# Another order of steps on four engines, a flag read in mid-program and no barrier at the end, in a four-layer graph network kernel

## The chip, the cores and the metric

The kernel runs on all 8 cores of one Trainium2 chip, with no traffic between them. Each core computes 8 of the 64 graphs. The metric is the device time in microseconds of the slowest core, as the median of several executions. A core has five engines with a program each, which run in order and meet only at semaphores: TensorE (PE, matmuls), VectorE (DVE), ScalarE (ACT), GpSimd (POOL) and SyncE (SP, which here issues DMAs).

## The reference

Four graph layers over `x` (64 graphs, 128 nodes, 64 features) and a 0/1 adjacency `adj`, each followed by a layer norm over the sum with its input:

```
x = layernorm(x + L0(x, adj))    # PNA: mean, max, min, std over neighbours, times 3 degree scalers, then a matmul
x = layernorm(x + L1(x, adj))    # adj @ (x @ W) + bias
x = layernorm(x + L2(x, adj))    # adj thinned where a node has over 10 neighbours; weighted sum of the quartiles
                                 # of the neighbours' features; then an MLP 64-128-64
x = layernorm(x + L3(x, adj))    # (adj + I) @ x / row sum
```

The neighbourhoods are small, so maximum and quantiles are taken over at most 13 and 11 slots. Inputs with larger ones take a general path, which these inputs don't.

## The kernel before

A core's 8 graphs are handled in two turns of four, turn 0 and turn 1, which are independent. The work is cut into some hundred named steps. A string for each engine writes out by hand in which order it takes them: `g0:1-0@1` is step `g0` with arguments 1 and 0, of turn 1. A step waits for the semaphores of its inputs, so an engine that waits in one step holds back all that stand behind it. The steps that matter here, in the order of a turn:

- `gt`, `cd`, `ne`, `sk`, `dr` (VectorE, and GpSimd for `sk`): sort keys of the nodes, and which links are dropped in L2. `dr` needs `sk` of its turn. `rs` sums the adjacency rows, which come by a DMA of their own (`adjR`). `ws` sums the weights, which GpSimd's `wc` centres; behind `wc` GpSimd does `odd` (which counts inputs out of the ordinary into `excess`) and then `sk@1`.
- `va`, `rk2`, `so2`, `cr`, `ptr` (TensorE, each with a step of ScalarE behind it): keys of the thinned adjacency and the permutation.
- `ng` (VectorE) makes the negative parts without which the slot gathers `g0` (TensorE, 8 fills of a turn, through two PSUM banks `ring` that ScalarE empties with `e0`) can't start; `tr` (VectorE) takes the maxima of the slots.
- `mt`, `ya`, `ymx`, `yb` and for turn 1 `yc` (TensorE): L0's output; `n0q`, `rt:0`, `nx:0`: its norm, `x1`. `b1`, `b2x`, `b2`, `n1q`, `rt:1`, `nx:1`: L1 and its norm, `x2`. `r1` and `r2` split `x2` in three bf16 parts.
- `g2` (TensorE, 4 fills through `ring`, emptied by `e2`): the neighbours' features gathered by slot, from `x2`. `so` (VectorE): a sorting network of 66 minima and maxima over the slots, `so:lo-hi` its steps from lo to hi. `wr` (TensorE) makes weights in `ring`, `wg` (VectorE) multiplies them in, `ax` (TensorE) sums, `o2e` empties.
- `c2`, `c3`, `c4`, and `c2e`, `y2e` (ScalarE): the MLP; `n2q`, `rt:2`, `nx:2`: norm, `x3`; `c6`, `n3q`, `ep`, `rt:3`, `nx:3`: L3 and its norm, `xo`, which SyncE stores.
- `kw` and `wu` are fillers: matmuls whose result nobody reads (two of 512 columns, and one). `c4x` and `b2x` write a bias and the residual into PSUM.
- `ck` (TensorE and VectorE) turns `excess` into the integer `overi`, which says whether the general path is needed.

All five programs stand in one block, which ends with a barrier of the engines. Behind it every engine loads `overi` into a register and branches over the general path.

Of the kernel before, what the change touches and what calls it, by code (L numbers as in the profile page):

```python
# [158 lines left out]
class Turn:  # L159
# [13 lines left out]
    wu:0@0 wu:1@0 wu:2@0 wu:3@0 wu:4@0 wu:5@0 wu:6@0 kc@0 rk@0 wu:7@0 wu:8@0 wu:9@0 wu:10@0 lv@0 rk@1 wu:11@0  # L173
    wu:12@0 qp@0 kc@1 wu:13@0 qp@1 so1@0 q1@0 q1@1 q2@0 q2@1 va@0 ss@0 rk2@0 ss@1 g0:0-0@0 so2@0 g0:0-1@0 g0:1-0@0
    g0:1-1@0 cr@0 lv@1 g0:2-0@0 ptr@0 g0:2-1@0 wp@0 so1@1 mt@0 g0:3-0@0 g0:3-1@0 ya:0@0 ymx:0@0 g0:0-0@1 ya:1@0
    yb:0@0 ymx:1@0 g0:0-1@1 mt@1 yb:1@0 va@1 g0:1-0@1 g0:1-1@1 ya:0@1 rk2@1 g0:2-0@1 g0:2-1@1 b1@0 so2@1 b2x@0
    b2@0 g0:3-0@1 cr@1 ya:1@1 ptr@1 g0:3-1@1 c4x@0 ymx:0@1 g2:0@0 yb:0@1 ymx:1@1 g2:1@0 yb:1@1 yc:0@1 kw:0@0
    kw:1@0 yc:1@1 kw:2@0 kw:3@0 kw:4@0 kw:5@0 kw:6@0 b1@1 kw:7@0 b2x@1 b2@1 kw:8@0 kw:9@0 kw:10@0 kw:11@0 kw:12@0
    kw:13@0 kw:14@0 kw:15@0 g2:0@1 g2:1@1 kw:16@0 kw:17@0 kw:18@0 kw:19@0 kw:0@1 kw:1@1 kw:2@1 kw:3@1 kw:4@1
    kw:5@1 kw:6@1 kw:7@1 wr:0@0 wr:1@0 kw:8@1 kw:9@1 kw:10@1 wr:2@0 wr:0@1 b3@0 kw:11@1 kw:12@1 ax:0@0 kw:13@1  # L180
    b3@1 ax:1@0 kw:14@1 kw:15@1 ax:2@0 kw:16@1 kw:17@1 kw:18@1 kw:19@1 wr:1@1 c2@0 wr:2@1 ax:0@1 ax:1@1 ax:2@1
    c3@0 c2@1 c4@0 c3@1 c4x@1 c4@1 c6@0 c6@1 ck@0"""
SCALAR_ORDER = """
    tb@0 rke@0 rke@1 qo@0 qo@1 pm@0 k1@0 pl@0 pm@1 pl@1 vt@0 lg@0 ac@0 rk2e@0 asq@0 e0:0-0@0 k2@0 e0:0-1@0 rl@0
    e0:1-0@0 e0:1-1@0 sg@0 sd@0 e0:2-0@0 e0:2-1@0 bx@0 mts@0 k1@1 e0:3-0@0 e0:3-1@0 pte@0 yme:0@0 ac@1 asq@1 rl@1
    sd@1 yse:0@0 yme:1@0 e0:0-0@1 e0:0-1@1 yse:1@0 mts@1 vt@1 n0q@0 rt:0@0 e0:1-0@1 e0:1-1@1 rk2e@1 e0:2-0@1
    e0:2-1@1 b1e@0 k2@1 n1q@0 sg@1 e0:3-0@1 rt:1@0 pte@1 e0:3-1@1 yme:0@1 e2:0@0 yse:0@1 yme:1@1 e2:1@0 yse:1@1
    n0q@1 rt:0@1 b1e@1 n1q@1 rt:1@1 e2:0@1 e2:1@1 o2e@0 c2e@0 o2e@1 y2e@0 c2e@1 n2q@0 rt:2@0 y2e@1 n2q@1 rt:2@1
    n3q@0 rt:3@0 n3q@1 rt:3@1"""
VECTOR_ORDER = """  # L190
    bz@0 nb@0 gt@0 cd@0 ne@0 ol@0 nb@1 bs@0 la@0 pl@0 P@0 fl@0 ws@0 gt@1 ne@1 ol@1 rs@0 dr@0 rs@1 ng@0 f1@0 em@0
    h0:0-13@0 f2@0 we@0 f3@0 s2@0 h2:0-3@0 cd@1 ng@1 la@1 fl@1 pl@1 P@1 tr:0-0-4@0 em@1 tr:0-4-10@0 h0:0-4@1
    tr:1-0-10@0 h0:4-13@1 we@1 h2:3-11@0 dr@1 za:0@0 za:1@0 zb:0@0 zb:1@0 nx:0@0 tr:0-0-10@1 s2@1 h2:0-11@1 nx:1@0
    r1@0 r2@0 tr:1-0-10@1 so:0-18@0 nx:0@1 so:18-36@0 nx:1@1 r1@1 so:36-42@0 r2@1 so:42-66@0 so:0-24@1 wg:0@0
    wg:1@0 so:24-30@1 wg:2@0 so:30-66@1 wg:0@1 wg:1@1 wg:2@1 nx:2@0 nx:2@1 ep@0 nx:3@0 ep@1 nx:3@1 ck@0"""
# [1568 lines left out]
```

## Time and profile before

| | |
|---|---|
| time, median of 3 runs (lowest to highest) | 108.56 us (107.8 to 109.12) |
| the profiled execution: its own time, its span (slowest core) | 109.3 us, 107.6 us |
| spans of the 8 cores | 103.7 to 107.6 us |
| busy on the slowest core | PE 91.3 us, DVE 73.7, ACT 48.2, POOL 29.0 |

The span runs from the first to the last instruction of a core. All durations below are from that one execution, mostly of core 0, the slowest. Busy TensorE time includes the fillers, so that its share doesn't say how much of it is needed.

### The profile page before, as it was taken

How to read it: one execution, taken by the hardware profiler on the slowest of the kernel's cores; microseconds unless marked ns; L12 is line 12 of the kernel's file. 1: busy time of each engine (PE TensorE's matmuls, PEld its weight loads, DVE VectorE, ACT ScalarE, POOL GpSimd, SP SyncE). 2: the span in 40 equal slices, each digit the busy share in tenths (PEclk: the TensorE clock that was granted, in tenths of full speed). 3: DMA queues.
4: the chain of work that ended last, by engine and by line, in shares of the span. 5: the costliest groups of instructions: out<-in, count | busy, mean ns of one | idle time of the engine just before them, and what ended most of it. 6: DMA issues, size and time to landing. Idle time of an engine off the chain costs nothing.

```text
span 107.6 us, 2006 instructions; the slowest of 8 cores (103.7 to 107.6 us)
## 1 busy us (share of the span) xinstructions
PE 91.3 (85%) x620; PEld 61.9 (58%) x620; DVE 73.7 (68%) x333; ACT 48.2 (45%) x164; POOL 29.0 (27%) x77
## 2 busy tenths in 40 slices
...
DMA packets 2021, 3.06 MB, mean 28 GB/s; under 512 B 499, under 2 KB 1398, under 8 KB 2006
## 3 DMA queue, kind: packets, MB, share of 16 engines
...
q8 instruction: 6, 0.10, 0.4%
...
## 4 chain that ended last, share of the span: by engine, by line
PE 68%; DMA 10%; DVE 8%; SPq 3%; ACT 3%; issue 1%; DVEq 0%
PE pna L467 20%; PE ring L464 15%; DMA adjR<-adj_rows_dram 10%; PE rest L464 9%; PE adj L464 6%; PE adj L467 5%; PE rest L467 4%; PE ring L467 4%; PE pna L464 3%; DVE hot L1501 3%; ACT sq L974 2%; DVE slot L1501 1%; DVE drop L1348 1%; DVE drop L1345 1%; PE pna L591 1%
## 5 line engine op out<-in xcount | busy, mean ns | idle before, releaser
L467 PE MATMUL pna<-constb 128*128 128x512 bf16 x80 | 18.9, 379 | 0.0
L467 PEld LDWEIGHTS pna<-constb 128*128 128x128 bf16 x80 | 7.6, 100 | 8.0 <-issue 0.5
L1501 DVE TENSOR_TENSOR hot<-slot 128x32 f32<-128x32 f32 (+5 forms) x34 | 9.0, 299 | 3.8 <-ACT slot L1013 3.8
L464 PE MATMUL ring<-hot,parts 128*128 128x512 bf16 (+1 forms) x48 | 11.5, 350 | 0.0
L1409 DVE TENSOR_TENSOR slot<-slot 128x32 f32<-128x32 f32 (+5 forms) x36 | 8.5, 287 | 0.8 <-ACT slot L950 0.4
L1465 DVE RECIPROCAL st<-st 128x4 f32<-128x4 f32 x8 | 1.4, 177 | 11.1 <-ACT st L1044 11.1
L950 ACT ACTIVATE slot<-ring 128x512 f32<-128x512 f32 (+1 forms) x16 | 7.8, 517 | 1.7 <-PE ring L464 1.5
L1501 DVE TENSOR_TENSOR slot<-slot 128x32 f32<-128x32 f32 (+5 forms) x34 | 8.4, 275 | 0.0
L1008 ACT ACTIVATE x2T<-rest 128x256 f32<-128x256 f32 x2 | 0.8, 385 | 15.5 <-PE rest L464 15.5
L467 PE MATMUL ring<-all_zero 128*128 128x512 bf16 x14 | 6.7, 629 | 1.0 <-DVE all_zero L1291 1.0
L1170 POOL TENSOR_TENSOR adjD<-constf,rows 128x512 f32<-128x512 f32 x2 | 2.1, 1041 | 16.9 <-DVEq L1435 16.9
L1013 ACT ACTIVATE slot<-ring 128x384 f32<-128x384 f32 (+1 forms) x8 | 4.1, 508 | 5.6 <-PE ring L464 5.5
L464 PEld LDWEIGHTS ring<-hot,parts 128*128 128x128 bf16 x48 | 4.9, 101 | 3.0 <-issue 0.4
L1362 DVE TENSOR_SCALAR hot<-key 128x64 bf16<-128x64 bf16 (+5 forms) x26 | 5.2, 277 | 0.9 <-ACT key L867 0.7
L1501 DVE TENSOR_TENSOR hot<-hot 128x32 f32<-128x32 f32 (+5 forms) x24 | 5.7, 264 | 0.0
L1501 DVE TENSOR_TENSOR slot<-hot 128x32 f32<-128x32 f32 (+5 forms) x22 | 5.3, 264 | 0.0
L467 PE MATMUL ring<-emp,rowsel 128*128 128x384 bf16 (+1 forms) x16 | 5.3, 329 | 0.0
L974 ACT ACTIVATE sq<-adj 128x64 f32<-128x64 f32 x16 | 3.4, 224 | 2.9 <-PE adj L464 2.7
L863 ACT ACTIVATE rankT<-rest,constf 128x512 bf16<-128x512 f32 x2 | 1.4, 688 | 6.2 <-DMA constf<-consts_f_dram 3.6
L464 PE MATMUL rest<-slot,constf 128*128 128x256 f32 (+2 forms) x20 | 4.1, 321 | 0.0
L464 PE MATMUL ring<-hot,rest 128*64 128x384 bf16 (+1 forms) x32 | 4.1, 334 | 0.0
L467 PE MATMUL pna<-QQ,adjT 128*128 128x128 f32 x16 | 4.0, 434 | 0.0
...
## 6 DMA issues: line engine op xcount, KB each, us to landing
...
```

Of the source, the lines that this page charges most:

```text
L464: return nc.tensor.matmul(*a, start=False, stop=True, skip_group_check=True, **k)
L467: return nc.tensor.matmul(*a, start=True, stop=True, skip_group_check=True, **k)
L591: last = nc.tensor.transpose(cols(PQ[t.b], g), m3[t.b][:, g, 0:2, :].rearrange("p k d -> p (k d)"), ident)
L863: A(flat(rankT[t.b][:, :, :]), PZ[t.b][:, :], ACT.Relu, bias=not_member).then_inc(s["rank"], 1)
L950: A(slot0[t.b][:, graph_of(k), lo:hi], ring[fill_at["g0", t.n, 2 * k + j][0]][:, 0:hi - lo], ACT.Copy).then_inc(s["slot0"], 1)
L974: last = A(sq[t.b][:, g, :], z[:, g, :], ACT.Square, accum_out=st[t.b][:, 0, g:g + 1])
L1013: A(slot2[t.b][:, c, lo:hi], ring[fill_at["g2", t.n, 2 * c + j][0]][:, 0:hi - lo], ACT.Copy).then_inc(s["slot2"], 1)
L1170: own(V.tensor_tensor(adjD[t.b][:, :, :], to_graphs(ident), rows[:, DEN1, t.graphs].unsqueeze(2).broadcast_to([128, G, N]), ALU.mult))
L1362: V.tensor_scalar(hot[t.b][:, :, OFF0[k]:OFF0[k] + CAP0[k]], key1[t.b][:, :, 0:CAP0[k]], k + 1.0, None, ALU.is_equal).then_inc(s["hot0"], 1)
L1409: mark((what, t.n, h), V.tensor_tensor(dst, dst, src, ALU.max))
L1465: own(V.reciprocal(st[t.b][:, 0, :], st[t.b][:, 1, :]))
L1501: mark(("sort", t.n, k), V.tensor_tensor(low if is_min else wire(t, b, 1 - sb_, width), low, high, ALU.min if is_min else ALU.max))
```

## The change

The order strings of TensorE, ScalarE and VectorE are new, and cut in two: what stands in `..._LAST` comes behind the read of the flag. `ck` moves from the very end to the place behind `b2x@1` on TensorE and behind `so:48-66@0` on VectorE, and writes into a free column of turn 1's bank. Then each engine waits for `over_c`, loads `overi`, and goes on with its last part. The block with its barrier is gone. TensorE's branch is announced by a hint beforehand. Fillers: 20 `kw` of each turn become 5 and 9; 14 `wu` at the start become 18, and 14 more stand in the tail. GpSimd's order is unchanged.

```diff
 TENSOR_ORDER = """
...
+    yc:0@1 kw:0@0 yc:1@1 kw:1@0 kw:2@0 kw:3@0 kw:4@0 b1@1 b2x@1 ck@1 b2@1"""
+TENSOR_LAST = """
+    c4x@0 g2:0@1 g2:1@1 wr:0@0 kw:0@1 wr:1@0 b3@0 c4x@1 ax:0@0 wr:2@0 kw:1@1 kw:2@1 kw:3@1 kw:4@1 ax:1@0 kw:5@1
+    kw:6@1 kw:7@1 ax:2@0 b3@1 c2@0 wr:0@1 kw:8@1 c3@0 wr:1@1 c4@0 kw:9@1 wr:2@1 ax:0@1 ax:1@1 ax:2@1 wu:18@0 wu:19@0
+    c2@1 c6@0 wu:20@0 wu:21@0 c3@1 wu:22@0 wu:23@0 c4@1 wu:24@0 wu:25@0 wu:26@0 wu:27@0 wu:28@0 wu:29@0 wu:30@0
+    wu:31@0 c6@1"""
...
+SCALAR_LAST = """
+    c2e@0 y2e@0 n2q@0 o2e@1 rt:2@0 c2e@1 n3q@0 y2e@1 n2q@1 rt:2@1 rt:3@0 n3q@1 rt:3@1"""
...
+VECTOR_LAST = """
+    nx:2@0 ep@0 nx:2@1 nx:3@0 ep@1 nx:3@1"""
...
                 pe.wait_ge(over_a, 1)
-                pe.wait_ge(s["xo"], given(t))
-                new(PQ[t.b][0:1, 0:1], excess[:, 3:4], ones_f).then_inc(over_b, 1)
+                pe.wait_ge(s["x1"], given(t))
+                add(PA[t.b][0:1, 511:512], excess[:, 3:4], ones_f).then_inc(over_b, 1)
...
-        with nc.Block() as block:
...
+        run(VECTOR_ORDER, dve_part)
+        run(TENSOR_ORDER, pe_part)
+        run(SCALAR_ORDER, act_part)
+        run(GPSIMD_ORDER, pool_part)
...
+        for engine in (nc.sync, nc.scalar, nc.gpsimd, nc.vector, nc.tensor):
+            engine.wait_ge(over_c, 1)
         any_over = nc.values_load(overi[0:1, 0:1], min_val=0, max_val=8192)
-        with nc.If(any_over > 0):
+
+        run(VECTOR_LAST, dve_part)
+        near_end(nc.tensor)
+        run(TENSOR_LAST, pe_part)
+        run(SCALAR_LAST, act_part)
+        for n in range(TURNS):
+            store(nc.sync, Turn(n))
+
+        for engine in (nc.sync, nc.scalar, nc.gpsimd, nc.vector):
+            engine.br_cond(any_over < 1, "finish", "general")
+        nc.tensor.br_cond(any_over < 1, "finish", "general").branch_hint(far[nc.tensor])
...
+        nc.switch_bb("finish")
+        nc.sync.wait_ge(stored, 16 * TURNS)
```

The new strings move steps as follows. A row is a line, an operation, output<-inputs, shape, and the semaphores waited for.

VectorE around `ng@1` (the row that writes `parts0_1`), before. `level_at`, `filled`, `placed` are early steps of turn 1:

```order
L1373 TENSOR_SCALAR hot2_0<-key2_0 128x4x128 [waits key2]
L1373 TENSOR_SCALAR hot2_0<-key2_0 128x4x128 x2
L1255 COPY counts<-adj1 128x4 [waits count_ps]
L1379 TENSOR_SCALAR parts0_1<-parts0_1 128x12x64 [waits p0c]
L1265 TENSOR_TENSOR level_at_1<-adj1,own_level_1 128x60 [waits chain_dve,level_ps]
L1283 COPY filled<-adj1 56x1 [waits made,level_ps]
L1271 TENSOR_REDUCE placed_1<-level_at_1 128x4 [waits chain_dve]
```

and now, with the two halves of `dr@1` (`drop`) ahead of it:

```order
L1353 TENSOR_SCALAR drop_1<-near_1,skp_1 128x128 [waits skips,chain_dve]
L1353 TENSOR_SCALAR drop_1<-near_1,skp_1 128x128 x3
L1356 SCALAR_TENSOR_TENSOR drop_1<-near_1,skp_1,drop_1 128x128 [waits chain_dve] x4
L1370 TENSOR_SCALAR hot_1<-key1_1 128x4x16 [waits key1]
L1370 TENSOR_SCALAR hot_1<-key1_1 128x4x16
L1387 TENSOR_SCALAR parts0_1<-parts0_1 128x12x64 [waits p0c]
L1405 TENSOR_TENSOR m3_1<-m3_1,sq_1 128x4x64 [waits asq]
```

`ng@1` has moved from a place ahead of turn 0's maxima to behind `dr@1`, which waits for `skips`, the result of GpSimd's `sk@1`.

TensorE behind turn 1's L1 matmul (`adj1<-bdw,AxT_1`, step `b2@1`), before:

```order
L467 MATMUL adj1<-bias_part,ones_row 128x256 [waits x1]
L464 MATMUL adj1<-x1_1,constf 128x256
L464 MATMUL adj1<-bdw,AxT_1 128x128 [waits AxT]
L464 MATMUL adj1<-bdw,AxT_1 128x128
L467 MATMUL pna0<-constb 128x512 [waits x1]
L467 MATMUL pna0<-constb 128x512
```

and, behind six more such pairs of fillers:

```order
L467 MATMUL pna0<-constb 128x512 [waits x1]
L467 MATMUL pna0<-constb 128x512
L467 MATMUL ring0<-sgnT_1,table 128x128 [waits table_in,slot2,padded,sgnT]
L464 MATMUL ring0<-sgnT_1,table 128x128
L464 MATMUL ring0<-hot2_1,x2_1 64x384 [waits x2,hot2]
```

and now (`constf,excess` is `ck@1`, `adj0<-x2_0` is `c4x@0`, `ring0<-sgnT_1` begins `g2:0@1`):

```order
L475 MATMUL adj1<-bias_part,ones_row 128x256 [waits x1]
L472 MATMUL adj1<-x1_1,constf 128x256
L472 MATMUL adj1<-constf,excess 1x1 [waits x1,over_a]
L472 MATMUL adj1<-bdw,AxT_1 128x128 [waits AxT]
L472 MATMUL adj1<-bdw,AxT_1 128x128
L1624 TENSOR_LOAD overi [waits over_c]
L340 BRANCH_PREFETCH_HINT
L475 MATMUL adj0<-bias_part,ones_row 128x256 [waits x2]
L472 MATMUL adj0<-x2_0,constf 128x256
L475 MATMUL ring0<-sgnT_1,table 128x128 [waits table_in,slot2,padded,sgnT]
L472 MATMUL ring0<-sgnT_1,table 128x128
```

The fillers ahead of turn 1's gather `g2` are gone, and a wait for `over_c` and a register load stand there.

VectorE at the end of turn 0's sort (`slot2_0`, `hot2_0` are its two sides), before:

```order
L1501 TENSOR_TENSOR hot2_0<-hot2_0 128x2x48 [waits chain_dve]
L1501 TENSOR_TENSOR slot2_0<-slot2_0 128x2x128 [waits chain_dve]
L1501 TENSOR_TENSOR hot2_0<-hot2_0,slot2_0 128x2x96 [waits chain_dve]
L1501 TENSOR_TENSOR slot2_0<-slot2_0,hot2_0 128x2x16 [waits chain_dve]
L1501 TENSOR_TENSOR hot2_1<-slot2_1 128x2x16 [waits slot2]
L1501 TENSOR_TENSOR hot2_1<-slot2_1 128x2x16
L1501 TENSOR_TENSOR slot2_1<-slot2_1 128x2x16
L1501 TENSOR_TENSOR hot2_1<-slot2_1 128x2x16
```

and now:

```order
L1509 TENSOR_TENSOR hot2_0<-hot2_0 128x2x48 [waits chain_dve]
L1509 TENSOR_TENSOR slot2_0<-slot2_0 128x2x128 [waits chain_dve]
L1509 TENSOR_TENSOR hot2_0<-hot2_0,slot2_0 128x2x96 [waits chain_dve]
L1509 TENSOR_TENSOR slot2_0<-slot2_0,hot2_0 128x2x16 [waits chain_dve]
L1536 CAST overi<-adj1 1x1 [waits over_b]
L1520 TENSOR_TENSOR slot2_0<-slot2_0,ring0 128x2x128 [waits w_ps,chain_dve]
L1520 TENSOR_TENSOR hot2_0<-hot2_0,ring0 128x2x128
L1509 TENSOR_TENSOR hot2_1<-slot2_1 128x2x16 [waits slot2]
```

The flag is written when turn 0's sort is done, and the first weighting of turn 0 (which waits for `w_ps`, from `wr:0@0`) stands ahead of turn 1's sort.

## Rows read from the trace of the kernel before

**Rows 1.** Spans of two cores.

```profile
core 0: 107.6 us, clock 0.929
...
core 4: 106.8 us, clock 0.956
```

**Rows 2.** Core 0, line 1603, the end of the first block (durations in ns).

```profile
L1603 SPq COMPARE_BRANCH  x1: 33/33/33, 103.0 to 103.0; - x1
```

**Rows 3.** Core 0, line 1626, the load of `overi` (ns).

```profile
L1626 PEldq TENSOR_LOAD <-overi x1: 488/488/488, 103.4 to 103.4; - x1
```

**Rows 4.** Core 0, the branch behind it (ns).

```profile
bacc.py:44 PEldq COMPARE_BRANCH  x1: 3598/3598/3598, 104.0 to 104.0; - x1
bacc.py:44 SPq COMPARE_BRANCH  x1: 50/50/50, 104.2 to 104.2; - x1
```

**Rows 5.** Timeline of core 0, the last `xo` (start us, us, engine, line, operation).

```profile
100.80 0.42 DVE L1470 TENSOR_TENSOR xo<-pna,st 128x256 f32<-128x256 f32 x1
...
101.25 0.34 SPq L443 DMA_DIRECT2D out_dram<-xo  x1
```

**Rows 6.** Timeline, VectorE, core 0 (first row) and core 4.

```profile
15.07 0.69 DVE L1288 TENSOR_REDUCE counts<-adjR 128x4 f32<-128x512 f32 x1 [1.14 <-DMA adjR<-adj_rows_dram]
...
14.33 0.73 DVE L1345 TENSOR_SCALAR drop<-near,skp 128x128 bf16<-128x128 bf16 x4
14.98 1.13 DVE L1348 SCALAR_TENSOR_TENSOR drop<-near,skp,drop 128x128 bf16<-128x128 bf16 x4
```

**Rows 7.** Timeline of GpSimd, core 4.

```profile
21.83 0.47 POOL L1112 TENSOR_SCALAR rawmean<-rawmean 128x8 f32<-128x8 f32 x1 [0.29 <-POOL bias_part L1151]
...
36.03 0.24 POOL L1142 TENSOR_SCALAR skp<-skp 128x8 f32<-128x8 f32 x1
```

**Rows 8.** Waits of core 0 (engine, line <- releaser: us in total, times, longest).

```profile
POOL odd_case L1190 <- DVE filled L1283: 3.1, 1, 3.1
```

**Rows 9.** Timeline of core 0, VectorE and TensorE.

```profile
26.49 0.35 DVE L1379 TENSOR_SCALAR parts<-parts 128x768 bf16<-128x768 bf16 x1
...
34.19 0.33 PE L467 MATMUL ring<-emp,rowsel 128*128 128x384 bf16 x1
```

**Rows 10.** Chain of waits of core 0 (start us, us, what).

```profile
35.17 0.33 PE rest L467 x2
35.49 1.12 PE rest L464 x8
36.61 0.65 PE pna L464 x4
37.26 0.65 PE adj L467 x4
...
50.22 0.43 PE adj L464 x2
```

**Rows 11.** Timeline of VectorE in the sorts, core 0 (three rows) and core 4.

```profile
56.85 1.24 DVE L1501 TENSOR_TENSOR hot<-slot 128x32 f32<-128x32 f32 x2 [3.78 <-ACT slot L1013]
...
71.90 0.18 DVE L1501 TENSOR_TENSOR slot<-slot,hot 128x32 f32<-128x32 f32 x1
...
88.24 0.41 DVE L1512 TENSOR_TENSOR slot<-slot,ring 128x64 f32<-128x64 f32 x3
...
55.49 1.24 DVE L1501 TENSOR_TENSOR hot<-slot 128x32 f32<-128x32 f32 x2 [3.78 <-ACT slot L1013]
```

**Rows 12.** Timeline of TensorE, core 0.

```profile
67.11 0.10 PEld L467 LDWEIGHTS ring<-sgnT,table 128*128 128x128 bf16 x1
...
70.98 5.35 PE L467 MATMUL pna<-constb 128*128 128x512 bf16 x24
```

**Rows 13.** Stretches of core 7 (start:end length, busy us of each engine, PEclk, DMA).

```profile
4.00:7.00 3.00, 0.00 (x0) 0.00 (x0) 0.36 (x3) 0.00 (x0) 0.50 (x3) 1.00 0.79 144
...
8.00:13.00 5.00, 4.61 (x25) 2.81 (x26) 3.56 (x12) 1.38 (x2) 4.02 (x14) 0.50 0.99 300
```

**Rows 14.** Timeline of TensorE in the tail, core 0.

```profile
95.86 1.06 PE L467 MATMUL pna<-x,adjD 128*128 128x64 f32 x8
```

More of the change, by code:

```diff
@@ L172 @@
 TENSOR_ORDER = """
[L173 to L182, printed above, removed]
@@ L183 @@
-SCALAR_ORDER = """
[L184 to L189, printed above, removed]
@@ L190 @@
[L190 to L195 removed]
+    wu:0@0 wu:1@0 wu:2@0 wu:3@0 wu:4@0 wu:5@0 wu:6@0 wu:7@0 wu:8@0 wu:9@0 wu:10@0 wu:11@0 rk@0 wu:12@0 kc@0 wu:13@0
@@ new lines @@
+    wu:14@0 wu:15@0 lv@0 qp@0 wu:16@0 kc@1 qp@1 so1@0 q1@0 wu:17@0 rk@1 q1@1 q2@0 va@0 ss@0 rk2@0 lv@1 g0:0-0@0
+    so2@0 g0:0-1@0 q2@1 g0:1-0@0 g0:1-1@0 cr@0 g0:2-0@0 g0:2-1@0 ptr@0 so1@1 g0:3-0@0 g0:3-1@0 wp@0 mt@0 ss@1
+    ymx:0@0 ya:0@0 yb:0@0 ymx:1@0 ya:1@0 yb:1@0 g0:0-0@1 g0:0-1@1 va@1 g0:1-0@1 g0:1-1@1 mt@1 g0:2-0@1 rk2@1 b1@0
+    so2@1 g0:2-1@1 b2x@0 b2@0 cr@1 ya:0@1 ptr@1 g0:3-0@1 ymx:0@1 g0:3-1@1 g2:0@0 g2:1@0 ymx:1@1 yb:0@1 ya:1@1 yb:1@1
+    yc:0@1 kw:0@0 yc:1@1 kw:1@0 kw:2@0 kw:3@0 kw:4@0 b1@1 b2x@1 ck@1 b2@1"""
@@ L329, in adj_kernel, with near_end @@
         steps, ends = plan_sort()
+        far = {}
+        def near_end(engine):
+            far[engine] = engine.mark_branch_hint_location()
         C = G * D
@@ L437, in adj_kernel @@
                      wr=count_fill("w", len(WFILLS), "weighed"))
-        run(TENSOR_ORDER, {n: noted.get(n, lambda t, *which: None) for n, _, _ in parse(TENSOR_ORDER)})
+        run(TENSOR_ORDER + TENSOR_LAST, {n: noted.get(n, lambda t, *which: None) for n, _, _ in parse(TENSOR_ORDER + TENSOR_LAST)})
         def store(sp, t):
```

46 lines of the change are left out of this document (26 added, 20 removed).

## The prediction

> **What bounds the kernel now.** I read four views in this order: the spans of the cores, the timeline of the end, the chain of waits, and the timelines of VectorE and TensorE in the sorts. The span is set by core 0, 107.6 us; core 4, with a late start of another kind, needs 106.8 [rows 1]. All sums below start from core 0's span.
>
> The end first. The last `xo` is ready at 101.22 (100.80 + 0.42), its store is issued at 101.25 [rows 5], and SyncE sees it landed at 103.0 [rows 2]. Only then come the barrier, the register load of 0.49 us [rows 3] and the branch, which takes TensorE 3.60 us and SyncE 0.05 [rows 4]: 104.0 + 3.6 = 107.6, the span. So 4.6 us lie behind the landing, in which nothing is computed.
>
> Ahead of that there are two long stretches. In the first, up to about 56 us, the chain of waits runs over TensorE row after row [rows 9]: what counts is the TensorE work ahead of turn 0's sort and what it must wait for. In the second, from 56.85 to 88.65 (88.24 + 0.41) on core 0, VectorE sorts and weights without a gap: turn 0's sort from 56.85 to 72.0, turn 1's and all weights behind it in 16.65 [rows 11]. TensorE has already made turn 1's slots (67.11 to 70.98) under turn 0's sort [rows 12]; its fillers look like work on the chain and are not what VectorE waits for. Then 12.6 us of tail from 88.65 to 101.22.
>
> **The end (-4.6).** The load and the branch now come earlier or beside other work. SyncE issues the last store, branches (0.05) and waits for the landing, which was the time 103.0. TensorE branches behind `c6@1`, some 2.1 us ahead of `xo`; even at 3.60 us without help from the hint it is through 1.5 us behind `xo`, under the 1.8 of the store. So the span ends with the landing: 107.6 - 103.0 = 4.6. That is the surest term; if SyncE's branch cost what TensorE's costs, 101.3 + 0.35 + 3.6 = 105.2 would be the end, and 2.2 of it would be lost.
>
> **Turn 0's way to its sort (-0.7 to -3.1, taken -2.4).** `dr@0` no longer stands behind `rs@0`, so that core 0's wait of 1.14 for the adjacency rows, and the sum of 0.69, leave the chain [rows 6]. But `ng@1` now stands behind `dr@1`, and `dr@1` behind GpSimd's `sk@1`; GpSimd's order is the old one. On core 4 GpSimd is busy without a gap from 21.83 until `skp` is done at 36.3 [rows 7], and its start there hangs on the sum of the weights, `ws`, which has moved back on VectorE and comes at about the same time. Then `dr@1` takes 0.73 + 1.13 [rows 6], two masks and `ng@1` about 0.5 (`ng@1` itself 0.35 [rows 9]): the first gather of turn 1 can start at about 38.8. TensorE reached it at 34.19 on core 0 before [rows 9], and by then will have done more: it waits there, with nothing queued but turn 1's work.
>
> From that gather to the start of the sort it was 56.85 - 34.19 = 22.65. Out of this stretch go the rest of turn 0's L0 output, now done ahead: `ya` 0.33 + 1.12, two `yb` of 0.65, `ymx` 0.65, together 3.4; and `ya`, `yb`, `ymx` of turn 1 and `c4x@0`, now done behind: 1.45 + 0.65 + 0.65 + 0.55 = 3.3 [rows 10]. That leaves 16.0. ScalarE's evictions in it are nearly as long, so I count on nothing better. Core 4: 38.8 + 16.0 = 54.8 against 55.49 [rows 11], 0.7 earlier. Core 0: GpSimd had a hole of 3.1 us in front of `odd`, waiting for `filled`, which now comes earlier [rows 8], while `ws` comes later; of the 3.1 I take 1 as won. With 37.75 + 16.0 = 53.75 its sort starts 3.1 earlier. The slowest core lies between; -2.4, nearer to core 0, since the span I start from is core 0's.
>
> **Turn 0's sort (+0.8).** Five masks of turn 1's `h2` come into it (about 0.5), and `nx:0@1` waits a little, 0 to 0.6, because `ymx:1@1` and `ya:1@1` now stand ahead of `yc@1`. The range is 0.5 to 1.1.
>
> **The wait for the flag (+5.4 to +8.4, taken +6.9).** This is the term against the change. Before, turn 1's `g2` ran under turn 0's sort. Now TensorE stops behind `b2@1` until VectorE has done the whole of `so:48-66@0` and `ck@1`, since `over_c` comes from there. Behind the stop are queued `c4x@0`, both `g2@1`, and `wr:0@0`; and VectorE's next step, `wg:0@0`, waits for `wr:0@0`, with all of turn 1's sort behind it. So VectorE stands idle for: the register load 0.49 [rows 3], `c4x@0` 0.54 [rows 10], `g2@1` 3.87 (67.11 to 70.98), four matmuls of 256 columns for `wr:0@0` 0.43 (a filler of 512 takes 0.22) [rows 12], and two hand-overs: 5.4. Nothing covers it.
>
> On top comes the clock. TensorE will have stood idle for more than 6 us by my times (`b2@1` is done some 9 us after the sort starts, `ck@1` comes 16 us after it). On core 7 TensorE had no work from 4 to 7, and from 8 to 13 its matmuls ran at a granted clock of 0.50, 1.2 GHz, though it was busy for 4.6 of the 5 us [rows 13]. So `c4x@0` and the beginning of `g2@1` will run at half speed: the 4.9 us of matmuls grow by 1.5 if the full clock is back 3 us after the restart, by 3 if it takes 6. Core 7 was already back after 13 to 14, about 7 us after the fall; the fall here would come some 3 us into the idle time, so that 3 us of half clock are left. 5.4 + 1.5 = 6.9.
>
> **The tail (-1.0).** `c3@0` and `c4@0`, each in the form of `c6` with 1.06 us [rows 14], no longer stand between turn 1's steps; `c6@0`, with two fillers, now stands ahead of `c3@1` and covers `c2e@1`'s 0.7. Net between -1.5 and +0.5 of 12.6; I take -1.0. The fillers in the tail lie in waits for ScalarE. Turn 1's sort itself and the weights keep their 16.65.
>
> **Sum.** -4.6 - 2.4 + 0.8 + 6.9 - 1.0 = -0.3: a span of 107.3. The profiled execution took 109.3, 1.7 over its span, and lay 0.74 over the median of the runs: 107.3 + 1.7 - 0.74 = 108.3 us.
>
> **Rivals.** *Faster: the clock holds and turn 0 wins its share.* If TensorE's clock is not halved at the restart, the wait costs 5.4; with core 0's gain of 3.1 and a tail of -1.3: -4.6 - 3.1 + 0.5 + 5.4 - 1.3 = -3.1, 105.5 us. For it: core 0's hole in GpSimd [rows 8] is real, and the wait for the adjacency rows goes [rows 6]. Against: core 7's row [rows 13].
>
> *Slower: TensorE starves at `ng@1`.* By my times TensorE is done with turn 0's L0 output at about 35.4 and waits until 38.8 for `ng@1`. That is as long as core 7's hole, so the clock can fall here too, and then 3 us of the gathers run at half speed, in a stretch where TensorE is the bound: 1.5 us. With core 4's gain of 0.7 the start becomes +0.8, and the sum -4.6 + 0.8 + 0.8 + 6.9 - 1.0 = +2.9, 111.5 us. It decides when `skp` of turn 1 comes later than about 36 on the slowest core; before, it came at 36.3 there and did no harm, because `ng@1` stood ahead of it [rows 7, 9]. The kernel gets slower by over 1% once turn 0's gain falls below about 1.0.
>
> *The end is not won.* SyncE's branch at 0.05 [rows 4] speaks against it. If its target has to be fetched, the 2.2 us above come back: 110.5 us. The Trainium skill's page "Runtime: NRT & Kernel Launch", section "Instruction fetch mechanics", says that a taken branch whose target isn't in the engine's instruction window must wait until the page is fetched by a DMA; by that rule TensorE's 3.60 us is such a fetch, and SyncE's program, which has little to jump over, would be spared as the trace shows it.
>
> **How the numbers follow.** Forecast 0.40 (107.2 to 109.5), the faster rival 0.33, the slower 0.22, the lost end 0.05. A measurement of this kernel tells about 1% from no change, 107.5 to 109.6. Faster by over 1%: the faster rival and the low edge of the forecast, 0.40; within 1%: 0.33; slower: 0.27. The range reaches to the bounds of the first two terms on either side, 105.0 to 111.2.
>
> **What would show it.** In the profile after: no instruction but SyncE's wait behind the last landing; a hole on VectorE of 5.4 to 8.4 us between its cast to `overi` and the first multiplication by `ring`, ended by TensorE; a granted clock of 0.50 at TensorE's register load; a hole on TensorE ahead of turn 1's first gather that ends with `parts`; turn 0's sort beginning at 53 to 55 us on the slowest core. I am wrong if turn 0's sort starts before 52, or if the hole on VectorE is under 5 us; and if the tail's fillers don't keep the clock up, its f32 matmuls take twice as long and 3 us and more are added.

## The result and the profile after

The changed kernel takes 115.67 us (median of 5 runs, 114.53 to 117.1) beside 108.92 us of the kernel before (107.8 to 110.18): a ratio of 1.060, with an interval of 1.048 to 1.072. It is slower by 6 per cent, and lies outside the range of 105.0 to 111.2. In some executions the cores of one die run at a lower clock and the time is longer (115.68 us beside 105.13 in experiment 4): medians are over all executions, ratios over those without it.

The profiled execution took 114.81 us, 1.7 over its span, as before. Spans of two of its cores:

```profile
core 0: 111.6 us, clock 0.923
...
core 4: 113.1 us, clock 0.894
```

Core 4 is now the slowest, and its span is 5.5 us longer than core 0's before [rows 1]; on six of the eight cores the clock is lower. All rows of after below are of core 4. First VectorE from the start of the sort to the end (start us, us, engine, line, operation, and idle time ahead of it with what ended it). They answer to [rows 11] and [rows 5]:

```profile
54.95 0.78 DVE L1509 TENSOR_TENSOR hot<-slot 128x32 f32<-128x32 f32 x2 [0.55 <-ACT slot L1023]
55.65 0.18 DVE L1509 TENSOR_TENSOR slot<-slot 128x32 f32<-128x32 f32 x1
55.75 1.26 DVE L1509 TENSOR_TENSOR hot<-slot 128x32 f32<-128x32 f32 x1
56.93 1.18 DVE L1509 TENSOR_TENSOR slot<-slot 128x32 f32<-128x32 f32 x2
58.03 2.06 DVE L1509 TENSOR_TENSOR hot<-slot 128x256 f32<-128x256 f32 x4
60.01 0.99 DVE L1509 TENSOR_TENSOR slot<-slot 128x256 f32<-128x256 f32 x4
...
69.46 0.18 DVE L1473 RECIPROCAL st<-st 128x4 f32<-128x4 f32 x1 [1.42 <-ACT st L1054]
...
74.44 0.14 DVE L1536 CAST overi<-adj 1x1 int32<-1x1 f32 x1
81.51 0.42 DVE L1520 TENSOR_TENSOR slot<-slot,ring 128x256 f32<-128x256 f32 x1 [6.93 <-PE ring L472]
...
97.78 0.41 DVE L1520 TENSOR_TENSOR slot<-slot,ring 128x64 f32<-128x64 f32 x3
...
110.23 0.42 DVE L1478 TENSOR_TENSOR xo<-pna,st 128x256 f32<-128x256 f32 x1
```

Three things are to be seen. The sort starts at 54.95, not at 56.85. Its first steps are slow: two of 32 columns (of four graphs each) take 0.78 us, one takes 1.26 where its neighbour takes 0.18, two take 1.18, and four of 256 columns take 2.06 where the next four take 0.99. And between the cast of the flag at 74.44 and the first multiplication by `ring` at 81.51 VectorE stands idle for 6.93 us. From there on it goes as before: 81.51 to 98.19 is 16.68, and the tail to 110.65 is 12.46, against 16.57 and 12.57.

GpSimd's timeline at the same time, on the same core:

```profile
54.54 1.04 POOL L1178 TENSOR_TENSOR adjD<-constf,rows 128x512 f32<-128x512 f32 x1 [19.19 <-DVEq L1443]
55.65 1.30 POOL L1180 TENSOR_TENSOR adjD<-adjD,adjT 128x512 f32<-128x512 f32 x1
56.92 1.03 POOL L1178 TENSOR_TENSOR adjD<-constf,rows 128x512 f32<-128x512 f32 x1
58.03 1.54 POOL L1180 TENSOR_TENSOR adjD<-adjD,adjT 128x512 f32<-128x512 f32 x1
```

These are the four wide steps of `ad`, which make the scaled adjacency `adjD` for `c6` in the tail. In the kernel before they stood here, on the same core (first and last of the four):

```profile
51.85 1.04 POOL L1170 TENSOR_TENSOR adjD<-constf,rows 128x512 f32<-128x512 f32 x1 [15.58 <-DVEq L1435]
...
55.31 1.27 POOL L1172 TENSOR_TENSOR adjD<-adjD,adjT 128x512 f32<-128x512 f32 x1
```

There VectorE had finished its maxima at 51.7 and was idle for 3.78 us until 55.49, waiting for ScalarE's last slots [rows 11]. `ad` ran in that idle time, and only its last step reached into the sort (55.31 + 1.27 = 56.58). In the changed order VectorE waits only 0.55 us there, and all four fall on the sort.

TensorE, the first gather of turn 1 (in answer to [rows 9]) and the surroundings of the flag (in answer to [rows 12]):

```profile
37.20 0.81 PE L472 MATMUL rest<-yms,PTf 128*128 128x192 f32 x4
37.85 0.33 PE L475 MATMUL ring<-emp,rowsel 128*128 128x384 bf16 x1
...
64.83 0.84 PE L475 MATMUL rest<-adjT,x 128*64 128x128 f32 x8 [2.82 <-DVE x L1476]
...
66.91 1.22 PE L472 MATMUL adj<-bdw,AxT 128*128 128x128 f32 x4
75.27 0.38 PE L475 MATMUL adj<-bias_part,ones_row 128*128 128x256 bf16 x1 [7.14 <-DVE overi L1536]
...
81.01 0.28 PE L475 MATMUL ring<-sgnT,table 128*128 128x256 bf16 x1
```

The gather follows at 37.85 directly upon turn 0's last product (37.20 + 0.81), so nothing starves on this core; on five others (1, 2, 3, 5, 6) TensorE waits 0.3 to 1.6 us there for `ng@1`, at a granted clock of 1.00. At 64.83 it begins turn 1's L1 (`b1@1`), after 2.82 us of waiting for `x1` from VectorE. Behind 68.1 TensorE stands still until the flag, and from 75.27 to the end of `wr:0@0` at 81.3 it takes 6.0 us for what VectorE waits for. The load of the flag into TensorE's register (ns, in answer to [rows 3]):

```profile
L1624 PEldq TENSOR_LOAD <-overi x1: 487/487/487, 74.6 to 74.6; - x1
```

The clock in two stretches of the same core (length, busy us of PE, PEld, DVE, ACT, POOL, then PEclk, the DMA share and GB/s), in answer to [rows 13]:

```profile
64.00:74.00 10.00, 3.30 (x17) 1.99 (x17) 8.44 (x47) 1.61 (x10) 0.00 (x0) 0.56 0.00 0
75.00:78.00 3.00, 2.73 (x15) 1.44 (x16) 0.00 (x0) 0.13 (x1) 0.00 (x0) 0.50 0.00 0
```

Behind the read TensorE runs at a granted clock of 0.50, 1.2 GHz. The waits, summed (engine, line <- releaser: us, times, longest):

```profile
PE adj L475 <- DVE overi L1536: 7.1, 1, 7.1
DVE slot L1520 <- PE ring L472: 6.9, 1, 6.9
...
SPq L1668 <- DMA out_dram<-xo: 1.9, 1, 1.9
```

Last the end, in answer to [rows 2, 4]: the branches (ns) and SyncE's wait for the stores.

```profile
L1634 DVEq COMPARE_BRANCH  x1: 72/72/72, 110.2 to 110.2; - x1
L1634 SPq COMPARE_BRANCH  x1: 45/45/45, 111.1 to 111.1; - x1
...
L1635 PEldq COMPARE_BRANCH  x1: 3710/3710/3710, 107.5 to 107.5; - x1
...
L1668 SPq EVENT_SEMAPHORE  x1: 17/17/17, 113.0 to 113.0; - x1
```

TensorE's branch takes 3.71 us and is over at 111.2, under the landing. The span ends with the landing at 113.0, 2.45 us behind the end of the last `xo`. Before, it was 6.38 (107.6 less 101.22).

### The profile page after: what moved, and what is told of

It reads as the page before. It is cut to its first block, busy times and chain, and to the rows that moved or that the text cites. A ratio compares the mean times of both kernels' runs of the same rounds, so it can differ in the third digit from the quotient of the medians.

```text
span 113.1 us, 1929 instructions; the slowest of 8 cores (110.0 to 113.1 us)
## 1 busy us (share of the span) xinstructions
PE 87.1 (77%) x584; PEld 58.4 (52%) x588; DVE 75.8 (67%) x333; ACT 47.5 (42%) x164; POOL 28.2 (25%) x77
## 4 chain that ended last, share of the span: by engine, by line
PE 39%; DVE 30%; ACT 12%; DMA 6%; POOL 5%; issue 5%; ACTq 0%; DVEq 0%; POOLq 0%
PE ring L472 11%; DVE hot L1509 10%; DVE slot L1509 7%; DMA biases_less<-biases_dram 6%; PE rest L472 6%; PE adj L472 5%; PE pna L475 5%; PE adj L475 4%; PE ring L475 4%; ACT sq L984 3%; PE rest L475 3%; PE pna L472 3%; ACT slot L960 2%; DVE slot L1417 2%; DVE x L1478 1%
## 5 line engine op out<-in xcount | busy, mean ns | idle before, releaser
L472 PE MATMUL ring<-hot,parts 128*128 128x328 bf16 (+1 forms) x45 | 11.5, 368 | 0.3 <-DVE hot L1370 0.2
L475 PE MATMUL ring<-all_zero 128*128 128x512 bf16 x32 | 10.8, 468 | 1.0 <-DVE all_zero L1299 1.0
L1509 DVE TENSOR_TENSOR hot<-slot 128x32 f32<-128x32 f32 (+5 forms) x34 | 10.7, 350 | 0.6 <-ACT slot L1023 0.6
L1417 DVE TENSOR_TENSOR slot<-slot 128x32 f32<-128x32 f32 (+5 forms) x36 | 8.8, 292 | 2.4 <-ACT slot L960 1.7
L1509 DVE TENSOR_TENSOR slot<-slot 128x32 f32<-128x32 f32 (+5 forms) x34 | 9.3, 302 | 0.0
L475 PE MATMUL pna<-constb 128*128 128x512 bf16 x30 | 7.6, 379 | 0.0
L1520 DVE TENSOR_TENSOR slot<-slot,ring 128x256 f32<-128x256 f32 (+2 forms) x10 | 2.5, 283 | 7.0 <-PE ring L472 6.9
L475 PE MATMUL adj<-bias_part,ones_row 128*128 128x256 bf16 x4 | 1.3, 334 | 7.1 <-DVE overi L1536 7.1
L475 PEld LDWEIGHTS ring<-all_zero 128*128 128x128 bf16 x32 | 3.6, 123 | 4.1 <-issue 2.1
L1381 DVE TENSOR_SCALAR hot<-key 128x512 bf16<-128x512 bf16 (+5 forms) x22 | 4.3, 237 | 0.9 <-ACT key L889 0.7
L1370 DVE TENSOR_SCALAR hot<-key 128x64 bf16<-128x64 bf16 (+5 forms) x26 | 4.5, 230 | 0.1
```

Of the source, the lines that this page charges most:

```text
L472: return nc.tensor.matmul(*a, start=False, stop=True, skip_group_check=True, **k)
L475: return nc.tensor.matmul(*a, start=True, stop=True, skip_group_check=True, **k)
L1370: V.tensor_scalar(hot[t.b][:, :, OFF0[k]:OFF0[k] + CAP0[k]], key1[t.b][:, :, 0:CAP0[k]], k + 1.0, None, ALU.is_equal).then_inc(s["hot0"], 1)
L1381: V.tensor_scalar(hot2[t.b][:, :, OFF2[k]:OFF2[k] + CAP2[k]], key2[t.b][:, :, 0:CAP2[k]], k + 1.0, None, ALU.is_equal).then_inc(s["hot2"], 1)
L1417: mark((what, t.n, h), V.tensor_tensor(dst, dst, src, ALU.max))
L1509: mark(("sort", t.n, k), V.tensor_tensor(low if is_min else wire(t, b, 1 - sb_, width), low, high, ALU.min if is_min else ALU.max))
```

## The experiments

Experiments that ran together share their runs of the kernel before, and a ratio is to those: 107.97 us for experiments 1 to 4, 108.87 for 5, 6, 7 and 9, 108.5 for 8 and 10 to 12.

**1. The flag read late.** The reads move behind every engine's last step:

```diff
-        for engine in (nc.sync, nc.scalar, nc.gpsimd, nc.vector, nc.tensor):
-            engine.wait_ge(over_c, 1)
-        any_over = nc.values_load(overi[0:1, 0:1], min_val=0, max_val=8192)
         run(VECTOR_LAST, dve_part)
...
             store(nc.sync, Turn(n))
+        for engine in (nc.sync, nc.scalar, nc.gpsimd, nc.vector, nc.tensor):
+            engine.wait_ge(over_c, 1)
+        any_over = nc.values_load(overi[0:1, 0:1], min_val=0, max_val=8192)
```

> The changed kernel with one thing moved: the five waits for the flag and its load into registers stand behind every engine's last step, just ahead of the branch, instead of between the two halves of the strings. Order, fillers and end are as in the change. Theory (the flag's wait makes the hole): VectorE's 6.93 us between the cast of the flag and the first multiplication by TensorE's weights fall under 1 us, since TensorE no longer stands still behind the flag, and the time falls by about 6.5 us, from 115.7 to about 109.2. Rival (the half clock and the few fillers make the hole): TensorE still runs the last sum of turn 1 and the first weights late and at 0.50 of its clock, at least 3 us of the hole stay, and the time is about 112.

Measured: 108.86 us beside 107.97, ratio 1.011 (1.003 to 1.019). VectorE on the slowest core, cast and first multiplication:

```profile
73.05 0.14 DVE L1536 CAST overi<-adj 1x1 int32<-1x1 f32 x1
74.55 0.42 DVE L1520 TENSOR_TENSOR slot<-slot,ring 128x256 f32<-128x256 f32 x1 [1.36 <-PE ring L472]
```

6.9 us of idle time have become 1.36, on the other cores 0.1 to 1.6. The hole was the queue behind the flag.

**2. GpSimd's wide steps moved into the hole.**

```diff
             def ad(t):
                 pool.wait_ge(s["mx"], 2 * TURNS)
                 pool.wait_ge(rows_ok, 1)
+                pool.wait_ge(over_c, 1)
```

> The changed kernel with one wait added on GpSimd: its four wide steps for the scaled adjacency (1.03, 1.30, 1.03 and 1.54 us, written for the last sums of the tail) wait for the flag, so they fall into VectorE's idle 6.93 us instead of the first steps of turn 0's sort. Theory (GpSimd's wide steps hold up VectorE's): the first nine steps of turn 0's sort take no longer than in their later repetitions (the stretches of 0.78, 1.26, 1.18 and 2.06 us become 0.28, 0.18, 0.28 and 0.99), which is 3.5 us; of these up to 0.8 us may come back as a longer wait for turn 1's root, so the time falls by 2.7 to 3.5 us, to about 112.6. Rival (the sort's first steps are slow by themselves, as code that is fetched): they stay as long as they are and so does the time, 115.7.

Measured: 112.59 us, ratio 1.043 (1.038 to 1.048), 1.7 points less than the change. The time is what the theory said, but the kernel before was 1 us faster beside it too, so the gain is smaller, some 1.8 us: VectorE now waits 0.99 us for the first of turn 1's two roots (`rt:0`, where it did not wait before), and the hole behind the flag grew to 7.8 us on the slowest core. VectorE's first sort steps on the slowest core, and GpSimd's first wide step:

```profile
53.63 0.29 DVE L1510 TENSOR_TENSOR hot<-slot 128x32 f32<-128x32 f32 x2 [0.55 <-ACT slot L1023]
53.84 0.18 DVE L1510 TENSOR_TENSOR slot<-slot 128x32 f32<-128x32 f32 x1
53.94 0.19 DVE L1510 TENSOR_TENSOR hot<-slot 128x32 f32<-128x32 f32 x1
54.05 0.29 DVE L1510 TENSOR_TENSOR slot<-slot 128x32 f32<-128x32 f32 x2
54.25 1.00 DVE L1510 TENSOR_TENSOR hot<-slot 128x256 f32<-128x256 f32 x4
...
69.80 1.04 POOL L1179 TENSOR_TENSOR adjD<-constf,rows 128x512 f32<-128x512 f32 x1 [35.72 <-DVE overi L1537]
```

The same instructions now take 0.29, 0.18, 0.19, 0.29 and 1.00. Nothing in the sort's code was changed, so the slow start was not the sort's own: GpSimd held VectorE up, by 0.49 + 1.07 + 0.89 + 1.06 = 3.5 us; the slow rows stand alike on all eight cores of the changed kernel. The rule of the Trainium skill that bears on this is in "SBUF — State Buffer", section "Who interferes with whom": a VectorE instruction with both inputs in SBUF contends with a GpSimd instruction that reads SBUF, and whichever comes second is blocked until the first has finished. The trace agrees: each of GpSimd's four steps has one such delay on VectorE beside it, and a short step of VectorE gets through in between.

**3. Both.** Experiment 1 with `ad` in VectorE's waits of the tail:

```diff
                 pool.wait_ge(rows_ok, 1)
+                pool.wait_ge(s["weighed"], TURNS * len(WFILLS))
+                if t.n == 1:
+                    pool.wait_ge(s["x3"], 1)
```

> The changed kernel with both moved: the flag is read behind the last steps, and GpSimd's wide steps wait for the last weights of both turns (turn 1's also for turn 0's third normalization), so that they fall into VectorE's waits of the tail. Theory (the two causes are the whole loss): 6.5 and 2.7 to 3.5 us less than the changed kernel, 105.7 to 106.5, that is 2 to 3 per cent faster than the kernel before. Rival (the losses hide behind one another, another wait takes their place): 108 or more.

Measured: 105.62 us, ratio 0.976 (0.972 to 0.980). That is 3.2 us under experiment 1 and 7.0 under experiment 2, which each took one cause away. Together they bring 8.4 points against the change (1.060 to 0.976), more than the 4.9 and 1.7 that each brought alone. VectorE on the slowest core, from the first sort step over the root of turn 1 to the cast and the first multiplication:

```profile
55.50 0.30 DVE L1512 TENSOR_TENSOR hot<-slot 128x32 f32<-128x32 f32 x2 [0.54 <-ACT slot L1023]
...
62.18 0.18 DVE L1476 RECIPROCAL st<-st 128x4 f32<-128x4 f32 x1 [0.99 <-ACT st L1054]
...
71.31 0.14 DVE L1539 CAST overi<-adj 1x1 int32<-1x1 f32 x1
71.57 0.42 DVE L1523 TENSOR_TENSOR slot<-slot,ring 128x256 f32<-128x256 f32 x1
```

**4. The end alone.** The strings of before (with `ck` on TensorE behind `b2x@1`, on VectorE behind the last `wg`), and the change's end with late reads:

```diff
-... b2x@1 b2@1 ... c6@1 ck@0
+... b2x@1 ck@1 b2@1 ... c6@1
-... wg:2@1 nx:2@0 ... nx:3@1 ck@0
+... wg:2@1 ck@1 nx:2@0 ... nx:3@1
```

> The kernel before with its own order and fillers and the change's end alone: no barrier and no block, the flag cast behind the last weights and read behind the last steps of each engine, the branch with its hint. Theory (the end is worth 4.0 us wherever the order puts it, since the profile after shows 2.45 us from the last normalization's end to the span's end where before showed 6.4): 104.9 us. Rival (without the barrier the 3.6 us of TensorE's branch or the loads come up elsewhere): 107 to 109 us.

Measured: 105.59 us beside 107.97. The ratio, from two of its four executions (105.13 and 105.77), is 0.977, without an interval. That is 2.5 us, neither theory's number: the theory's 4.0 us, taken from this kernel before, would be 104.0. Within the span the end fell as forecast: on the slowest core from 6.4 to 1.8 us behind `xo`. But the time outside the longest span grew from 1.6 to 1.8 us to 2.6 to 3.0; in experiments 1 and 3 it is 2.5 to 3.0. The branches there (ns):

```profile
L1634 DVEq COMPARE_BRANCH  x1: 72/72/72, 101.1 to 101.1; - x1
L1634 SPq COMPARE_BRANCH  x1: 45/45/45, 102.2 to 102.2; - x1
...
L1635 PEldq COMPARE_BRANCH  x1: 391/391/391, 97.5 to 97.5; - x1
```

VectorE, whose last `xo` was ready at 101.0, branches behind its load; in the changed kernel it branched at once.

**5. The orders alone.** The changed strings, both halves in one, in the block of before, with `ck@0` last and the reads behind the barrier:

```diff
-        run(VECTOR_ORDER, dve_part)
...
+        with nc.Block() as block:
...
+                run(VECTOR_ORDER, vector_steps(dve))
```

> The changed orders and fillers of all engines with the end of the kernel before: the flag is summed and cast behind the last normalization, the block and its barrier stand, and no engine reads the flag early. Theory (the orders by themselves lose, as turn 0's sort runs beside GpSimd's wide steps and turn 0's weights interleave later, and the barrier costs 3.3 us beside the run that read the flag late, whose time was 108.86): 112 us, 3 to 4 per cent slower than before. Rival (the orders are a gain that the early read ate): 105 to 107 us.

Measured: 112.68 us beside 108.87, ratio 1.034 (1.025 to 1.042). From the first sort step to the last weights it took 36.0 to 36.4 us on the eight cores, against 31.8 before, and the sort began 0.3 us earlier in the mean of the cores (54.1 against 54.45). By themselves the orders lose.

**6. Only TensorE's four steps moved ahead of its read.**

```diff
-    yc:0@1 ... ck@1 b2@1"""
+    yc:0@1 ... ck@1 b2@1
+    c4x@0 g2:0@1 g2:1@1 wr:0@0"""
```

> The changed kernel with the split of TensorE's string alone moved: turn 0's bias sum with x2, turn 1's gathers of layer 1 and turn 0's first weights stand ahead of TensorE's read of the flag; all other engines read it where the change put it. Theory (the hole is these four steps queued behind the read, nothing else): VectorE's 6.9 us fall under 1.7 as where every engine read late; the time is that run's 108.9 us, or 0.7 less, since SyncE's read is out of the end (108.2). Rival (the other engines' early reads cost too, or the half clock keeps the hole open): 110 us or more, with 3 us of the hole left.

Measured: 108.84 us beside 108.87, ratio 0.997 (0.993 to 1.001). The hole is 0.1 to 1.6 us on the eight cores. So it was TensorE's early read that made the hole, by what stood behind it; that the other four cost anything does not show.

**7, 8. Fillers ahead of the flag.** Thirteen (up to `kw:17@0`), and then all twenty-one:

```diff
-    ... kw:4@0 b1@1 b2x@1 ck@1 b2@1"""
+    ... kw:4@0 kw:5@0 ... kw:9@0 b1@1 b2x@1 ck@1 b2@1
+    kw:10@0 ... kw:17@0 kw:18@0 kw:19@0 kw:10@1 ... kw:15@1"""
```

> The changed kernel with thirteen more fillers of two wide products each on TensorE: five ahead of turn 1's first product of layer 1, eight behind its last, so that TensorE stands idle less before it reads the flag. The read stays where the change has it. Theory (1.5 of the hole's 6.9 us are the half clock, the rest is the queue behind the flag): the granted clock over the hole rises from 0.69 to near 1, the hole is 5.0 to 5.6 us, and the ratio to before falls from 1.060 to about 1.046. Rival (the clock has no part in it): hole and ratio stay. Rival (the fillers get in the way of the flag's own sum): the cast comes later and the ratio rises over 1.065.

Measured: 114.45 us beside 108.87, ratio 1.055 (1.048 to 1.062). TensorE still stood idle for 3.7 us ahead of the read, its clock fell to 0.50, and the hole stayed: 6.7 to 6.9 us on seven cores and 7.8 on the eighth, where the changed kernel has 6.7 to 7.9. The ratio can't be told from the change's. The second run closes that gap.

> The changed kernel with twenty-one more fillers on TensorE, five ahead of turn 1's first product of layer 1 and sixteen behind its last, so that TensorE works up to the flag's read (with eight there it stood idle for 3.7 us ahead of the read, and its clock fell to half for the first products behind it: 5.8 us from the read to the first weights, against 5.0 in the run with both moved, without its wait). Theory (the half clock is about 1 us of the hole, the queue behind the flag the rest): the clock stays near 1, the hole shrinks from 6.9 to about 5.7 us, ratio to before 1.043 to 1.048 against 1.055 with the eight. Rival: the hole stays at 6.9 and the ratio at 1.055.

Measured: 112.06 us beside 108.5, ratio 1.035 (1.027 to 1.043). The slowest core, cast and first multiplication:

```profile
73.15 0.14 DVE L1537 CAST overi<-adj 1x1 int32<-1x1 f32 x1
78.72 0.42 DVE L1521 TENSOR_TENSOR slot<-slot,ring 128x256 f32<-128x256 f32 x1 [5.43 <-PE ring L473]
```

and its clock ahead of and behind the read:

```profile
64.00:73.00 9.00, 8.39 (x48) 4.27 (x48) 8.67 (x48) 1.61 (x10) 0.00 (x0) 1.00 0.00 0
73.00:76.00 3.00, 2.73 (x27) 1.44 (x27) 0.29 (x3) 0.49 (x1) 0.00 (x0) 1.00 0.00 0
```

The clock stays at 1.00 and the hole is 5.4 us on all eight cores. The half clock was 1.5 of the 6.9. The time fell more than the hole, since TensorE at full clock also brings turn 1's root in time: VectorE's wait of 1.42 us for it (at 69.46 in the profile after) is 0.20 here. It was 0.20 in experiment 7 already, so between these two runs the hole alone is what is known to have changed.

**9. SyncE's read ahead of its stores.** As experiment 4:

```diff
+        for engine in (nc.sync, nc.scalar, nc.gpsimd, nc.vector, nc.tensor):
+            engine.wait_ge(over_c, 1)
+        any_over = nc.values_load(overi[0:1, 0:1], min_val=0, max_val=8192)
         for n in range(TURNS):
             store(nc.sync, Turn(n))
```

> As the run with the change's end alone, with the five reads of the flag ahead of the two stores instead of behind them: SyncE then has its number before it waits for the output, and its branch follows the last store's issue at once. Theory (the runs that read late lie 2.5 to 3.0 us outside the longest span, the others 1.3 to 1.8, because SyncE's branch is 1 us later after the last normalization): the time outside the span falls to 1.3 to 1.8 us and the time from 105.6 to about 104.8. Rival (the time outside the span has to do with TensorE or another engine): no change, 105.6.

Measured: 105.41 us beside 108.87, ratio 0.964 (0.954 to 0.974); SyncE's branch now comes at 100.8, 0.4 us behind the last `xo` of the slowest core, and the time outside the span is still 2.5 to 2.7 us. The theory falls: it isn't SyncE's branch.

**10. The kernel before without the overlap.**

```diff
                 pool.wait_ge(s["mx"], 2 * TURNS)
+                pool.wait_ge(s["weighed"], TURNS * len(WFILLS))
```

> The kernel before with one wait added: GpSimd's wide steps for the scaled adjacency wait for the last weights of both turns. Theory (the 1.24 us of the first two sort steps hold 0.96 us of waiting for GpSimd's steps also in the kernel before): from the sort's first step to the first multiplication by the weights 18.85 instead of 19.81 us, the time 0.9 per cent less than before, ratio 0.991. Rival (the pair is slow by itself): 19.81 us and ratio 1.000.

Measured: 108.09 us beside 108.5, ratio 0.999 (0.995 to 1.003). VectorE on the slowest core:

```profile
55.21 0.29 DVE L1502 TENSOR_TENSOR hot<-slot 128x32 f32<-128x32 f32 x2 [3.78 <-ACT slot L1013]
...
59.33 0.18 DVE L1466 RECIPROCAL st<-st 128x4 f32<-128x4 f32 x1 [0.74 <-ACT st L1044]
```

The pair takes 0.29 instead of 1.24, but VectorE then waits 0.74 for turn 1's root, and to the first multiplication it is 19.68 instead of 19.81. The mechanism is there and the gain isn't: in the kernel before the overlap cost 0.1 us.

**11. The changed orders repaired, early reads.** Experiment 6, with `ad` as in experiment 3:

```diff
-    yc:0@1 ... ck@1 b2@1"""
+    yc:0@1 ... ck@1 b2@1
+    c4x@0 g2:0@1 g2:1@1 wr:0@0"""
...
+                pool.wait_ge(s["weighed"], TURNS * len(WFILLS))
+                if t.n == 1:
+                    pool.wait_ge(s["x3"], 1)
```

> The changed kernel with both repairs, the flag still read where the change has it by all engines but TensorE, which has turn 0's first weights ahead of its read, and GpSimd's wide steps in the tail. Theory: as the run that had both moved (105.62 beside 107.97 of before, ratio 0.976), with the time outside the span at 1.3 to 1.8 instead of 2.6 to 3.0 us while the last normalization's end to the span's end grows from 1.9 to 2.3: ratio 0.969 to 0.973. Rival: 0.976 or more.

Measured: 105.86 us beside 108.5, ratio 0.979 (0.972 to 0.986). The time outside the span is back at 1.3 to 1.4, but on four cores the landing comes 3.2 to 3.7 us behind `xo`, and on four (0, 3, 4, 5) the first weights are 1.4 us late. The steps that make them stand ahead of TensorE's read, so it isn't the read: on core 4 TensorE's granted clock is 0.50 from 69 to 71, in turn 1's gathers, and on core 1, whose weights are in time, it is 1.00. Experiment 3 has the same hole of 1.5 us, again with a fallen clock (0.61 from 66 to 68 on core 3), on two of its cores. What makes the clock fall on one core and not on another stays open. No gain over experiment 3.

**12. The order of before with the new end, all reads in idle time.** Experiment 9, `ad` as in 10, and VectorE's and ScalarE's reads right behind the cast (their last halves begin with `nx:2@0` and `o2e@1`):

```diff
+        near_end(nc.tensor)
+        run(TENSOR_LAST, pe_part)
         for engine in (nc.sync, nc.scalar, nc.gpsimd, nc.vector, nc.tensor):
             engine.wait_ge(over_c, 1)
...
         run(VECTOR_LAST, dve_part)
-        near_end(nc.tensor)
-        run(TENSOR_LAST, pe_part)
         run(SCALAR_LAST, act_part)
```

> The run with the order of before and the change's end, with two more edits: GpSimd's wide steps wait for the last weights of both turns, so that they fall into VectorE's 5.9 idle us of the tail; and VectorE and ScalarE read the flag right behind its cast, in waits that they have there anyway, TensorE behind its last step. Theory: the first two steps of turn 0's sort take 0.28 instead of 1.24 us (-0.96), and with VectorE's branch no longer 0.55 us behind the last normalization the time outside the longest span falls from 2.7 to 1.3 to 1.8 us (about -0.7): 105.4 less 1.7 is 103.7. Rival (neither is on the path): 105.4.

Measured: 104.57 us beside 108.5, ratio 0.967 (0.961 to 0.973): the lowest time of all, but by its ratio not to be told from experiment 9's 0.964, so the gain of 1.7 us that was expected does not show. The reads on the slowest core (ns):

```profile
L1537 DVE CAST overi<-adj x1: 140/140/140, 87.2 to 87.2; 1x1 int32<-1x1 f32 x1
L1627 SPq TENSOR_LOAD <-overi x1: 467/467/467, 87.4 to 87.4; - x1
...
L1627 DVEq TENSOR_LOAD <-overi x1: 546/546/546, 87.4 to 87.4; - x1
...
L1627 PEldq TENSOR_LOAD <-overi x1: 488/488/488, 96.7 to 96.7; - x1
```

The time outside the longest span is 1.65 to 1.8 us again. From the last `xo` of the slowest core to the end of the execution it is 4.0 us (103.9 less 99.90), against 4.6 in experiment 9 and 4.8 in experiment 4. That fits the early reads of VectorE and ScalarE, as in the changed kernel and experiments 6 and 11 (1.3 to 1.8 us); which of the two it is was not tried.

## Why the prediction was wrong

The terms, from core 0 of before to core 4 of after, and for experiment 3 (core 2, the slowest) in the same cuts:

| us | before | after | forecast | found | experiment 3 |
|---|---|---|---|---|---|
| start of turn 0's sort | 56.85 | 54.95 | -2.4 | -1.9 | -1.35 |
| first sort step to its end (after: to the cast) | 15.23 | 19.49 | +0.8 | +4.3 | +0.6 |
| cast to first weights | 0 | 7.07 | +6.9 | +7.1 | +0.3 |
| from there to the last weights | 16.57 | 16.68 | 0 | +0.1 | +0.1 |
| tail to `xo` | 12.57 | 12.46 | -1.0 | -0.1 | -0.1 |
| `xo` to the end of the span | 6.38 | 2.45 | -4.6 | -3.9 | -4.5 |
| sum | 107.6 | 113.1 | -0.3 | +5.5 | -5.0 |

**The step that failed is "Turn 0's sort (+0.8)".** It counted masks and one wait and took the sort's steps at their old length. It missed that GpSimd's `ad` ran in VectorE's idle 3.78 us, and that the new order fills this idle time. The evidence stood in the row it used: [rows 11] have "1.24" for two steps of 32 columns, where the same two take 0.29 in turn 1. Experiment 2 shows the cause (3.5 us on VectorE), experiment 3 that without it the term is +0.6. Of the 4.3 us on core 4, 2.6 are longer delays by GpSimd (3.5, less the 0.96 of before), and 1.2 are a longer wait for turn 1's second root `rt:1` (1.42 us, before 0.25), which TensorE at half clock brings later; the rest is the cast and masks. That wait hangs on the same cause: VectorE, held up, brings turn 1's `x1` late, TensorE waits 2.82 us for it, and its clock falls to 0.50 by 66. The wait for `rt:1` is 0.2 to 1.7 us on the eight cores of the changed kernel, and 0.2 on every core of experiments 2, 3 and 11, where `ad` has moved. (It is 0.2 too in experiments 7 and 8, where `ad` has not moved but five more fillers stand ahead of `b1@1`.)

**The wait for the flag was right in place, cause and size**: 6.93 us of idle time for 6.9, ended by TensorE (6.7 to 7.9 on the eight cores). Experiments 1 and 6 show the queue behind the read as its cause, and experiment 8 confirms the split into 5.4 and 1.5. **The end** was right in its mechanism, mis-sized by 0.7: the landing was seen 2.4 us behind `xo` instead of 1.8. **Turn 0's way** came near on the two cores compared, 1.9 for 2.4, by luck: turn 1's first gather was put at 38.8 behind a wait for `ng@1` and the sort 16.0 us behind it, that is 54.8 on core 4; it began at 37.85 without that wait, and the sort came 17.1 us behind it, as on all eight cores, at 54.95. Two errors of about 1 us cancelled. And the gain belongs to core 0, whose start was late. Over eight cores each, the sort starts at 53.9 in the mean of the nine profiles with the changed orders (53.3 to 54.5 by profile) and at 54.4 in that of the five with the old ones (54.1 to 54.7): 0.5 us is what the orders bring there. **The tail** was mis-sized: -0.1 for -1.0. VectorE waits 2.61, 2.16, 3.01 and 1.62 us there, 9.4 in all, where core 4 of before waited 9.2 in three pieces; `c3@0` and `c4@0` gave nothing back, as `c6@0` (1.00 us) and two fillers (0.59) now stand ahead of `c3@1` instead: it begins 4.69 us behind the last weights on core 4 of after, 4.59 on core 4 of before. That is read from the two timelines; no run moved these steps.

The faster rival needed the clock to hold, and it fell (0.50). The slower rival, TensorE starving at `ng@1` and falling to half clock there, did not happen: on the slowest core the gather began without a gap, and on the five cores that waited, 0.3 to 1.6 us, the clock held at 1.00. SyncE's branch took 0.045 us, so the end was won. The step from span to time missed as well: it took 0.74 off the profiled execution, while the median of the changed kernel lies 0.86 above its own. The errors of the terms add up to 5.8 us of span (rounded: 0.5, 3.5, 0.2, 0.1, 0.9, 0.7), 1.6 more came with this step. The range of 105.0 to 111.2 doesn't follow from the bounds that it names either, which give 106.1 to 111.5; the measured time lies outside both.

What the orders are worth by themselves: repaired, they give 0.976 and 0.979, and the order of before with the same end gives 0.977 and 0.964. Beside the new end no gain of the orders can be told.
